# Seven of 64 drives of a state-space scan formed by ScalarE and TensorE, with a rearranged prelude

## The diff under test

In seven steps (`TURNED`: steps 10, 13, 15, 21, 30, 38 and 40 of 64) VectorE has no drive to do. For these, TensorE turns dt*u of the half and group once (four 128 x 128 transposes, three times in all) and also B (twice); ScalarE copies both to SBUF. With tokens on partitions, the factor B of one state is one number for each partition, so ScalarE makes the drive by four scaled copies of 128 x 128 (`scaled_u`), and TensorE turns the four blocks back into the PSUM bank that the scan reads. The places of the turned tiles, of the copies and of the second projection in the orders of TensorE and ScalarE are set by step.

In the prelude the last of the four angle blocks is reduced and its sine taken in two halves; the turns of group 0 are copied and projected in pairs of batches, over two banks; the first dt product goes to bank 0 and waits for six gated blocks, no more for all eight; and the table for Silu is asked for ahead of the first Sin, no more between the last sine and the first Silu.

```diff
+        TURNED = (10, 13, 15, 21, 30, NK4 + 6, NK4 + 8)
+        uT = val0[:].rearrange("p b c -> p (b c)")[:, 0:HW]
+        bT = key0[:].rearrange("p b n -> p (b n)")[:, 0:HB * 2 * NS].rearrange("p (b s) -> p b s", b=HB)
+        u_scaled = W("xT").rearrange("p (n t) -> p n t", n=2)
+
+        def drives(q):
+
+            return q + 1 - sum(k <= q for k in TURNED)
+
...
+            def last_fraction(m):
+
+                ve.wait_ge(S("angle"), 7 + m)
+                ve.wait_ge(S("fraction"), 2 + m)
+                at = slice(m * 512, (m + 1) * 512)
+                whole, turns = s3_t[:, 1, at], s3_ang[:, 3, at]
+                then(ts(whole, turns, ROUND, None, ALU.add))
+                stt(turns, whole, ROUND, turns, ALU.subtract, ALU.subtract).then_inc(S("fraction"), 1)
+
             fraction(0)
             fraction(1)
             gate3(0)
             gate3(1)
             fraction(2)
+            last_fraction(0)
             landed(3, 0, 0)
-            fraction(3)
...
-            then(tt(dt[:, 0, h0], bank(3), dtu[:, 0, h0], ALU.subtract))
+            then(tt(dt[:, 0, h0], bank(0), dtu[:, 0, h0], ALU.subtract))
...
             def drive_of(q):
+                if q in TURNED:
+                    return
                 g, n, s = at_step(q)
                 ve.wait_ge(S("b_mm"), q + 1)
...
             def scan_of(q):
                 ve.wait_ge(S("fade"), q + 1)
-                ve.wait_ge(S("drive"), q + 1)
+                if q in TURNED:
+                    ve.wait_ge(S("b_mm"), q + 1)
+                else:
+                    ve.wait_ge(S("drive"), drives(q))
...
+            table_of(ACT.Silu)
             act(s3_sin, s3_th, ACT.Sin).then_inc(S("theta_sin"), 1)
...
-            sine(3)
-            columns_out(3, 0)
-            table_of(ACT.Silu)
+            for m in range(2):
+                ac.wait_ge(S("fraction"), 4 + m)
+                ins = act(s3_ang[:, 3, m * 512:(m + 1) * 512], s3_ang[:, 3, m * 512:(m + 1) * 512], ACT.Sin, scale=-2 * PI_F)
+            ins.then_inc(S("sine"), 1)
+            for m in range(2):
+                ac.wait_ge(S("turned"), 2 * B + 2 * (m + 1))
+                act(xcol[:, 2 * m:2 * m + 2], bank(4 - 3 * m)[:, 0:2 * T].rearrange("p (b t) -> p b t", b=2),
+                    ACT.Copy).then_inc(S("xcol"), 1)
...
-            step_abs(0, 3, bank(4))
+            step_abs(0, 0, bank(4))
             step_exp(0, bank(4))
             rows_b(0, 2)
-            step_relu(0, 3, bank(3))
+            step_relu(0, 0, bank(0))
...
+            def turned_u(m, k):
+
+                ac.wait_ge(*after("u_turned", m + 1))
+                act(uT, bank(k), ACT.Copy).then_inc(S("u_copied"), 1)
+
+            def turned_b(k):
+                act(bT, bank(k)[:, 0:HB * 2 * NS].rearrange("p (b s) -> p b s", b=HB), ACT.Copy)
+
+            def scaled_u(q):
+
+                k, s = TURNED.index(q), q % NS
+                if k >= 2:
+                    ac.wait_ge(S("b_mm"), TURNED[k - 2] + 1)
+                for b in range(HB):
+                    ins = act(u_scaled[:, k % 2, b * T:(b + 1) * T], uT[:, b * T:(b + 1) * T], ACT.Copy, scale=bT[:, b, s:s + 1])
+                ins.then_inc(S("u_scaled"), 1)
 
             def ahead(q):
...
+                if q == 6:
+                    ac.wait_ge(*after("u_turned", 1))
+                    turned_b(4)
+                    turned_u(0, 5)
+                if q == 17:
+                    turned_u(1, 5)
+                if q == NK4 + 2:
+                    ac.wait_ge(*after("u_turned", 3))
+                    turned_b(6)
+                    turned_u(2, 4)
+                for q_u, q_drive in zip((7, 10, 12, 18, 27, NK4 + 3, NK4 + 5), TURNED):
+                    if q == q_u:
+                        ac.wait_ge(S("u_copied"), RIDES["u_copied"][1] + at_step(q_drive)[0] * NH + at_step(q_drive)[1] + 1)
+                        scaled_u(q_drive)
                 if q == 8:
                     step_log(1, dt_l[:, 0], block_of(dt_e, 1))
...
-            turn_half(3, 0)
-            pe.wait_ge(S("xcol"), 5)
-            for n in range(NH):
-                project4(n, 0, 4 + n, "u_mm")
+            for b in range(HB):
+                pe.wait_ge(S("normed"), normed(3, b + 1))
+                turn(bank(4 - b // 2 * 3)[:, b % 2 * T:(b % 2 + 1) * T], xrow[:, 1, b], ident).then_inc(S("turned"), 1)
+            for m in range(2):
+                pe.wait_ge(S("xcol"), 5 + m)
+                for n in range(NH):
+                    ins = mm(bank(4 + n)[:, 2 * m * T:2 * (m + 1) * T], W("w_in")[:, n * P:(n + 1) * P], xcol[:, 2 * m:2 * m + 2],
+                             start=True, stop=True)
+                    if m:
+                        ins.then_inc(S("u_mm"), 1)
...
-            pe.wait_ge(S("gated"), 2 * NF)
+            pe.wait_ge(S("gated"), 6)
             for n in range(NH):
                 pe.wait_ge(S("u_in"), n + 1)
-                ins = steps(0, 3, n)
+                ins = steps(0, 0, n)
             ins.then_inc(S("dt_mm"), 1)
+            pe.wait_ge(S("gated"), 2 * NF)
...
-                mm(chain(q), pick[:, s], bc_parts[0:96, cols(g)], start=True, stop=True).then_inc(S("b_mm"), 1)
+                if q in TURNED:
+                    k = TURNED.index(q)
+                    pe.wait_ge(*after("u_scaled", k + 1))
+                    for b in range(HB):
+                        ins = turn(chain(q)[:, b * T:(b + 1) * T], u_scaled[:, k % 2, b * T:(b + 1) * T], ident)
+                    ins.then_inc(S("b_mm"), 1)
+                else:
+                    mm(chain(q), pick[:, s], bc_parts[0:96, cols(g)], start=True, stop=True).then_inc(S("b_mm"), 1)
+
+            def turn_b(g, k):
+
+                for b in range(HB):
+                    turn(bank(k)[:, b * 2 * NS:(b + 1) * 2 * NS], bc_f[0:2 * NS, (g * HB + b) * T:(g * HB + b + 1) * T],
+                         ident[0:2 * NS, 0:2 * NS])
+
+            def turn_u(m, k):
+
+                for b in range(HB):
+                    at = (m // 2 * HB + b) * T
+                    ins = turn(bank(k)[:, b * T:(b + 1) * T], dtu[:, m % 2, at:at + T], ident)
+                ins.then_inc(S("u_turned"), 1)
 
             def skip_term(n, g):
 
...
+                    if p == NS:
+                        pe.wait_ge(*after("u_copied", 2))
...
-                if q == 6:
-                    pe.wait_ge(S("xcol"), 6)
+                if q == 5:
                     pe.wait_ge(S("fold_vo"), 2)
-                if q in (6, 7):
-                    project4(q - 6, 1, q - 2, "u_mm")
+                    pe.wait_ge(S("drive"), 1)
+                    turn_b(0, 4)
+                    turn_u(0, 5)
+                if q == 16:
+                    pe.wait_ge(S("u_in"), 2 * NH)
+                    pe.wait_ge(S("dtu_ready"), 1)
+                    turn_u(1, 5)
+                if q == NK4 + 1:
+                    pe.wait_ge(S("kv_ctx"), 2)
+                    pe.wait_ge(S("dtu_ready"), 2)
+                    turn_b(1, 6)
+                    turn_u(2, 4)
+                if q == NK4 + 4:
+                    pe.wait_ge(*after("u_copied", 3))
+                if q == 7:
+                    pe.wait_ge(S("xcol"), 7)
+                    pe.wait_ge(*after("u_copied", 1))
+                    for n in range(NH):
+                        project4(n, 1, 4 + n, "u_mm")
                 if q == 12:
                     pe.wait_ge(S("u_in"), 2 * NH)
```

More of the change, by code:

```diff
@@ L70 @@
     "act3_second": ("gated", 2 * NF),
+    "u_turned": ("o_rows_mm", DH),
+    "u_copied": ("probT0", 2),
+    "u_scaled": ("o0", 2),
 }
@@ L647, in _ @@
             fraction(2)
+            last_fraction(0)
             landed(3, 0, 0)
-            fraction(3)
+            last_fraction(1)
             normal(3, 0, 0)
@@ L1920, in _ @@
             ins.then_inc(S("dt_mm"), 1)
-            stay_awake(4, 0)
+            stay_awake(4, 3)
             pe.wait_ge(S("diag_d"), NH)
```

## The program it belongs to

```python
# L1_attn, the state-space layer (8 batches x 256 channels x 16 states x 128 tokens)
xz = x @ W_in + b_in
x_proj, z = jnp.split(xz, 2, axis=-1)
u = _silu(x_proj)
A = -jnp.exp(A_log)
x_dbl = u @ W_x + b_x
Bm, Cm = jnp.split(x_dbl, 2, axis=-1)
dt = jax.nn.softplus(u @ W_dt + b_dt)
def step(h, inp):
    u_t, dt_t, B_t, C_t = inp
    dA = jnp.exp(dt_t[..., None] * A)
    h = h * dA + (dt_t * u_t)[..., None] * B_t[:, None, :]
    y_t = jnp.einsum('bds,bs->bd', h, C_t) + D_param * u_t
    return (h, y_t)
...
y = y * _silu(z)
return y @ W_out + b_out
# L0_ffn, the layer before it, of which the prelude is the end
hidden = jnp.einsum('bsd,df->bsf', x, W1) + b1
imag = w_imag * jnp.sin(theta + hidden * 0.1)
quantum_phase = jnp.cos(theta) * w_real + jnp.sin(theta) * w_imag
q = hidden + quantum_phase * imag * 0.1
return jnp.einsum('bsf,fd->bsd', relu(q), W2) + b2
```

## Baseline

| | before |
|---|---|
| median of 2 runs | 380.33 us (380.23 to 380.43) |
| the profiled execution | 380.0 us, span 378.2 us |
| PE busy | 311.2 us, 82% |
| DVE busy | 302.5 us, 80% |
| ACT busy | 220.3 us, 58% |
| POOL busy | 201.1 us, 53% |
| first scan starts, last scan ends | 148.44 us, 269.99 us |

### Profiler output for the unedited kernel

The page is one execution under the profiler, slowest core; times in us unless marked ns, Lnnn a source line. Parts: engine busy times, 40 slices in busy tenths (PEclk is TensorE's granted clock), DMA queues, the critical chain, the costliest instruction groups (busy, mean ns, idle before and its releaser), DMA issues. The chain is left out here.

```text
span 378.2 us, 5605 instructions
## 1 busy us (share of the span) xinstructions
PE 311.2 (82%) x1726; PEld 232.4 (61%) x1726; DVE 302.5 (80%) x741; ACT 220.3 (58%) x502; POOL 201.1 (53%) x239
## 2 busy tenths in 40 slices
PE   5868496667788989677878989978899989999992
PEld 2655495455464737443536956645688668989872
DVE  0898999995777779899999999999949434744934
ACT  4575333341256679577768546768556656765741
POOL 2499987662412231699999999788403700100111
PEclk9989599998999999989996999999999999999997
DMA  8900000000000003335443534534100000000001
GB/s 250 422 40 2 1 1 2 0 1 2 0 0 3 0 0 117 106 102 157 166 130 124 175 105 147 159 132 136 41 2 0 0 2 1 1 2 2 10 18 29
DMA packets 11525, 24.45 MB, mean 65 GB/s; under 512 B 1231, under 2 KB 2255, under 8 KB 11239
## 3 DMA queue, kind: packets, MB, share of 16 engines
q1 hardware_dynamic: 11495, 24.09, 19.0%
HBM read 23.50 MB, written 0.59 MB: 64 GB/s over the span
## 5 line engine op out<-in xcount | busy, mean ns | idle before, releaser
L1059 POOL TENSOR_TENSOR arena<-arena 128x512 f32<-128x512 f32 x63 | 80.0, 1279 | 26.3 <-DVE arena L695 24.7
L695 DVE TENSOR_TENSOR_SCAN arena<-arena,ps 128x512 f32<-128x512 f32 x64 | 77.2, 1207 | 0.1
L1328 ACT ACTIVATE arena<-arena,neg_a 128x508 f32<-128x508 f32 x64 | 43.2, 712 | 8.0 <-DVE arena L695 6.9
L1801 PE MATMUL ps<-first_in,arena 128*128 128x128 f32 x256 | 41.1, 285 | 4.7 <-POOL arena L1059 4.5
L688 DVE TENSOR_TENSOR ps<-arena,ps 128x512 f32<-128x512 f32 x64 | 43.1, 675 | 0.1
L1801 PEld LDWEIGHTS ps<-first_in,arena 128*128 128x128 f32 x256 | 32.2, 145 | 15.6 <-POOL arena L1059 9.1
L722 DVE TENSOR_REDUCE arena<-ps 128x2 f32<-128x496 f32 x32 | 21.4, 668 | 25.1 <-PE ps L1847 25.0
L1100 POOL TENSOR_TENSOR rstd<-veps,mhalf 128x4 f32<-128x4 f32 (+2 forms) x6 | 4.8, 810 | 68.8 <-DVE veps L810 35.8
L1626 PE MATMUL ps<-arena,first_in 128*128 128x128 f32 (+1 forms) x192 | 25.8, 296 | 14.0 <-POOL arena L933 14.0
L1785 PE MATMUL ps<-arena,pick_wide 96*128 96x512 bf16 x64 | 25.2, 399 | 14.7 <-DVE arena L695 14.2
L1626 PEld LDWEIGHTS ps<-arena,first_in 128*128 128x128 f32 x192 | 24.6, 209 | 16.8 <-POOL arena L933 16.6
(11 more groups left out here) (291 smaller groups left out, 797.4 us busy)
## 6 DMA issues: line engine op xcount, KB each, us to landing
arena<-c_rows_dram SPq DMA_DIRECT2D x64, 256.0 KB, 3.2
fold_in<-in_fold_dram SPq DMA_DIRECT2D x1, 2056.0 KB, 11.2
late_in<-in_late_dram SPq DMA_DIRECT2D x1, 1423.5 KB, 17.0
early_in<-in_early_dram SPq DMA_DIRECT2D x1, 921.5 KB, 13.1
xres<-in_x_dram SPq DMA_DIRECT2D x1, 512.0 KB, 13.6
kv_ctx<-in_context_dram SPq DMA_DIRECT2D x1, 480.0 KB, 7.1
first_in<-in_first_dram SPq DMA_DIRECT2D x1, 465.0 KB, 3.9
rows_in<-in_rows_dram SPq DMA_DIRECT2D x1, 384.0 KB, 14.1
```

Of the source, the lines that this page charges most:

```text
L695: nc.vector.tensor_tensor_scan(hist[:, q % NBUF], fade[:, q % NFADE], chain(q), 0.0, ALU.mult, ALU.add).then_inc(S("scan"), 1)
L1059: tt(seen[:, q % NBUF], hist[:, q % NBUF], c_wide[:, q % NBUF], ALU.mult).then_inc(S("read_out"), 1)
L1328: act(fade[:, q % NFADE].rearrange("p (b t) -> p b t", t=T)[:, :, 1:], dt[:, n, cols(g)].rearrange("p (b t) -> p b t", t=T)[:, :, 1:], ACT ...
L1801: ins = mm(y_bank(p // NS)[:, b * T:(b + 1) * T], seen[:, p % NBUF, b * T:(b + 1) * T], ident, is_transpose=True, start=False, stop=last a ...
```

## Measured

Slower: a run takes 1.8% more time than it did.

The changed kernel is slower: 387.13 us median of 11 runs, against 383.58 us for 10 runs of the kernel before taken with them; the ratio is 1.0177, 95% interval 1.0113 to 1.0241.

A forecast was written before the change was run, and what follows sets the result against it. VectorE was taken to set the pace of the state loop, and a chain through ScalarE's table load that of the prelude. Sum: 380.3 - 3.9 (drives) + 0.8 (stalls) - 1.2 (prelude) = 376.0 us, range 374.3 to 379.0.

The forecast's parts named there:

- what a removed drive is worth: State loop, VectorE: a step takes about 1.16 us without a drive, 1.71 with one; seven drives less save 3.9 us.
- the price of the copies: State loop, ScalarE: four scaled copies of 128 x 128 take 1.28 us, so it gets 7 x 1.28 us.
- the prelude: Before the first scan: without the table load ahead of the first Silu, the chain to that scan moves by 1.2 us.
- 0.8 us for stalls: State loop: one or two turned drives may come late behind ScalarE's tables at steps 8 to 9; 0.8 us lost.
- The rival of the prediction: State loop: each turned drive reaches TensorE about 1 us late, 7 us lost against 5.1 gained, 382 us; no chance given.
- GpSimd as the limit: State loop: GpSimd, busy 27.1 of 29 us, can hold up a faster scan through the four state buffers; no separate size.

## Looking back

### Why the prediction was wrong

The prediction was 376.0 us (range 374.3 to 379.0), 4.3 us less than before; the kernel came out slower, 387.13 us against 383.58, ratio 1.0177 (1.0113 to 1.0241).

**The main cause.** The scaled copies for steps 13 and 30 come late out of ScalarE, behind its table loads; TensorE and VectorE, which take their work in a fixed order, stand behind them, and step 15 meets a TensorE that has not caught up. In the trace of the changed kernel, ScalarE is busy without a gap from 167.86 to 180.89 us with scaled copies, three table loads and decays, so that TensorE waits 3.55 us for the copies of step 13; VectorE waits 3.23 us at the drive of step 14, 1.95 at that of 16 and, behind another block of table loads, 2.23 at that of 31. With only steps 13, 15 and 30 given back to VectorE the state loop took 122.3 us in place of 128.7 and the kernel 380.81 us (ratio 0.9985, 0.9927 to 1.0042). With all seven kept and the copies of these steps moved ahead in ScalarE's order, with no work taken away, the loop took 125.8 us and the ratio was 1.0000 (0.9954 to 1.0046) in one run and 1.0045 (0.9957 to 1.0134) in another; what was left is mostly one wait of 3.42 us behind step 15, whose copies then stood first behind the table loads. Kept busy by products that nothing reads, TensorE did the work behind its wait for step 13 in 1.3 us in place of 2.4, and the loop took 126.1 us: in that trace part of the loss is the lower of TensorE's clock levels behind the wait. The times alone do not show this part (ratio 1.0041, 0.9940 to 1.0142).

**Right: what a removed drive is worth.** The prediction gave 0.55 us for each, from a step of 1.71 us with a drive and 1.16 without. In the trace before, the scan ahead of the one at 177.98 us started 1.70 us earlier:

```profile
176.28 1.21 DVE L695 TENSOR_TENSOR_SCAN arena<-arena,ps 128x512 f32<-128x512 f32 x1
```

Pairs of scans without a drive between them took 2.32 us in the changed kernel, and 2.31 in the trace before. Seven drives are 3.9 us, and they were saved.

**Right: the price of the copies.** Four scaled copies were put at 1.28 us and took 1.27.

**Right in size, in the trace: the prelude.** It was put at 1.2 us; the stretch from ScalarE's first block of angles for the last sines to the first scan went from 30.8 to 29.7 us, and it was 29.7 in every trace with the new prelude. Between the load at 114.55 us and the one at 141.98 ScalarE has no table load in the changed kernel. The kernel with this part alone measured a ratio of 1.0017 (0.9960 to 1.0075), an interval too wide to show 1.1 us of 380.

**Wrong, and this decided the outcome: 0.8 us for stalls.** The prediction saw that one or two turned drives could come late behind ScalarE's table loads, and took 0.8 us for it. The waits of VectorE for TensorE inside the loop add up to 0.17 + 3.23 + 1.95 + 2.23 + 0.26 + 0.47 + 0.84 + 0.65 + 0.30 = 10.1 us, where the loop before had none. 10.1 less the 3.9 saved is 6.2 of the 7.1 us that the loop grew. Three readings went into this term:

- ScalarE's room was taken as an average, 22.4 busy of 29 us. What counts is the room between the block of table loads and the step that needs the copies, and there was next to none. In the trace before, ScalarE already worked from 163.78 to 172.36 us without a gap, and step 13 was scanned at 174.57; these are the first and the third of three loads and what followed:

```profile
164.51 1.28 ACT L1316 ACT_TABLE_LOAD   x1
...
169.04 1.28 ACT L1112 ACT_TABLE_LOAD   x1
...
170.44 1.92 ACT L1328 ACTIVATE arena<-arena,neg_a 128x508 f32<-128x508 f32 x3
```

- A late drive was priced as its own lateness. At step 13 the copies ended at 177.28 us, only 0.7 us after VectorE had finished its scans at 176.60. But VectorE's order has the drive of step 14 ahead of the scan of step 13, and TensorE's order has the turning of 13 and a sum ahead of the spread of B for 14. So VectorE went on at 179.83 us, 2.55 us after the copies. At step 30 the copies ended at 210.92, ahead of the end of the scans (212.04), and VectorE still waited until 214.27, since TensorE had begun its queue only with them.
- TensorE's clock was left out. Idle for 3.55 us, it came back at a granted clock of 0.50 (1.2 GHz), and these same pieces took 2.4 us in place of 1.3; work held up there also ran into that of step 15, behind which VectorE waited 1.95 us, and 0.33 with TensorE kept busy. At step 30 the clock was at 0.50 before TensorE's wait began; there the lateness decided, for with the copies early VectorE waited 0.33 us in place of 2.23 at the same clock.

The Trainium skill's page "PSUM — Partial Sum Buffer", section "Engine vs sequencer instructions", says that ScalarE and VectorE take their queues strictly in order and that matmuls start in program order. The trace of the changed kernel agrees: the spread of B for step 14 needed nothing of step 13, and still ran at 179.16 us only, after the turning of 13 (177.43) and the sum (178.30).

**The rival of the prediction was the right one, but held for unlikely.** It said that if each turned drive came 1 us late behind the table loads, 7 us would be lost against 5.1 gained, and the time would be 382 us. Its 382 us lay above the stated range. The copies late behind the table loads, and TensorE's order behind them, are what was measured; GpSimd had no part in it. The waits were 10.1 us, not 7, and they were not spread over seven drives: three made up 7.4 us of them.

**Wrong: GpSimd as the limit.** It was busy for 27.1 of 29 us in the fullest stretch, and the prediction feared that a faster scan would be held up there. No scan of the changed kernel waited for it.

**The losses of single drives do not add up.** With the new prelude and no turned drive the loop took 121.9 us; the four turned drives of steps 10, 21, 38 and 40 gave 122.3, those of 13, 15 and 30 alone 125.2, and all seven 128.7 us. 0.4 and 3.3 do not add up to 6.8. A likely reason, not tested by itself, is that the copies of step 10 (1.3 us) stand ahead of the tables and push back everything behind, and that each drive saved brings VectorE earlier to the next wait. Even the four better-placed ones gained nothing: 2.2 us of drives were saved and 2.3 us of small waits came in. 0.84 and 0.65 of them stand at the start of the second group, where the turning of B and dt*u is in TensorE's order; with that turning taken out, in the kernel with steps 13, 15 and 30 alone, both are gone. Of the rest of the loop's growth, about 0.9 us, 0.6 is one instruction of VectorE, one that forms the bf16 rows of B and C of the second group: it took 1.51 to 1.53 us in every trace of a kernel in which step 21 is turned, and 0.92 in the others; why stays open.

### What to carry to other kernels

When work moves from the busiest engine to one with room, don't read the room as an average: follow the receiving engine's own order in the timeline from its last long block to the moment the result is due. Then price the lateness with everything that stands behind it in the fixed orders of the engines in between, not with the gap alone. Work taken off the pacing engine also makes each later delivery due sooner, so several such moves can cost more than the sum of each: here 6.8 us against 0.4 and 3.3.

### What the runs showed of the hardware

TensorE's clock entered the result twice. Inside the loop, the first turning of a drive after a wait of 3.55 us in the changed kernel, of 2.71 us with three turned drives, and of 2.09 us with the copies ahead of the tables ran at a granted clock of 0.50 to 0.51 (1.2 GHz), and four 128 x 128 transposes took 1.06 to 1.09 us in place of 0.60. With products that nothing reads in the first of these waits the clock was 1.00 behind it. A long wait is not the only thing ahead of such a fall: in the changed kernel the clock was 0.50 from 207.5 us on, where TensorE had waited 0.87 and 0.88 us between short pieces of work, and in the kernel with the filling products it had fallen at 202.1 us in the same way.

Ahead of everything that changed, the clock between 100 and 110 us was 1.00 in four executions, with the first angle block at 117.60 to 118.58 us, and 0.54 to 0.61 in three, with that block at 121.92 to 123.21 us. Times of the kernel before lie between 379.5 and 386.7 us, and an effect of 1 us can't be seen in them, only in the length of its stretch in the trace.

A table load of ScalarE took 1.28 us, and the next function started 0.01 us after it (the load at 170.82 us, the Silu at 172.11). The Trainium skill, "ScalarE: Activation LUTs", section "What ACT_TABLE_LOAD costs", has about 1283 ns for the load and about 1380 ns more for a drain. The first figure agrees. These rows show nothing of the second: the function ahead of the load had ended at 170.80 us, so the whole change of tables took 1.31 us, and the measurement decides here.
